# A vision tower's images as straight code, with TensorE's stage-end waits moved to the first matmul that needs them

**Profile.** One profiled execution on the slowest core, in us unless ns is written; L12 is line 12 of the kernel. 1 busy time (PEld: TensorE's weight loads), 2 busy tenths in 40 slices (PEclk: granted clock), 3 DMA queues, 4 the chain that ended last, 5 costly groups with the idle time before them and its releaser, 6 DMA issues.

```text
span 6135.6 us, 101495 instructions
## 1 busy us (share of the span) xinstructions
PE 5165.2 (84%) x35108; PEld 3767.9 (61%) x35108; DVE 3323.9 (54%) x11156; ACT 1643.1 (27%) x3617; POOL 769.8 (13%) x1764
## 2 busy tenths in 40 slices
PE   4788888888888888888888888888888888888567
PEld 3566666666666666666666666666666666665255
DVE  4555555566555555664555556655555555554443
ACT  2232233222322332223223322232233222321100
POOL 1201111111011111110111111101111111000000
PEclk8888899988888999888889898888898988888677
DMA  1000000000000000000000000000000000000000
GB/s 52 4 3 5 3 5 4 5 5 5 3 5 3 5 4 5 5 5 3 5 3 5 4 5 5 5 3 5 3 5 4 5 5 3 3 1 4 24 0 0
DMA packets 19027, 34.42 MB, mean 6 GB/s; under 512 B 3102, under 2 KB 12560, under 8 KB 17856
## 3 DMA queue, kind: packets, MB, share of 16 engines
q1 hardware_dynamic: 10048, 18.85, 1.0%
q10 hardware_dynamic: 8448, 8.42, 0.5%
HBM read 18.78 MB, written 8.50 MB: 4 GB/s over the span
## 4 chain that ended last, share of the span: by engine, by line
PE 61%; DVE 25%; issue 9%; ACT 4%; DMA 0%; DVEq 0%; SPq 0%; POOL 0%; ACTq 0%; POOLq 0%
PE PS L678 60%; DVE t_mtok L1601 3%; DVE t_qkb L1586 2%; DVE t_qk L1471 2%; DVE PS L1480 2%; ACT t_h L1162 1%; DVE t_smalla L1403 1%; DVE t_mtok L1480 1%; DVE t_sq L1572 1%; DVE t_qr L1574 1%; DVE t_rsum L1641 1%; ACT t_qkb L1185 1%; DVE t_y L1499 1%; ACT t_qkb L1189 1%; DVE t_smalla L1404 1%
## 5 line engine op out<-in xcount | busy, mean ns | idle before, releaser
L678 PE MATMUL PS<-t_qk 128*86 128x214 f32 (+2 forms) x3072 | 709.7, 343 | 132.4 <-issue 128.3
L678 PE MATMUL PS<-t_shift,t_identb 128*128 128x256 bf16 (+4 forms) x2592 | 696.1, 270 | 0.0
L678 PE MATMUL PS<-t_qr,t_km 128*128 128x256 f32 x2048 | 647.2, 412 | 17.3 <-ACT t_pqlast L1250 17.3
L678 PEld LDWEIGHTS PS<-t_qk 128*86 128x86 f32 x3072 | 454.8, 183 | 247.0 <-issue 177.8
L1494 DVE SCALAR_TENSOR_TENSOR t_att<-t_relm,PS 86x470 f32<-86x470 f32 x512 | 327.1, 639 | 388.5 <-PE PS L678 349.5
L1202 ACT ACTIVATE t_att<-t_att 86x470 f32<-86x470 f32 x512 | 303.7, 593 | 865.5 <-DVE t_att L1494 828.9
L678 PE MATMUL PS<-t_qkb 128*128 128x256 bf16 (+3 forms) x2560 | 413.6, 289 | 129.9 <-ACT t_qkb L1189 66.9
L1480 DVE CUSTOM_DVE_ANT_0 PS<-PS,t_biasq 86x86 f32<-86x86 f32 (+2 forms) x1536 | 436.0, 352 | 86.7 <-PE PS L678 86.4
L678 PEld LDWEIGHTS PS<-t_qkb 128*86 128x86 bf16 (+2 forms) x2560 | 228.2, 133 | 336.7 <-issue 106.9
L678 PEld LDWEIGHTS PS<-t_qr,t_km 128*128 128x128 f32 x2048 | 349.2, 203 | 118.3 <-issue 25.9
L1628 DVE TENSOR_SCALAR t_km<-t_qr,t_headmask 128x256 f32<-128x256 f32 x512 | 193.8, 409 | 386.2 <-PE PS L678 385.3
(11 more groups left out here) (305 smaller groups left out, 9216.6 us busy)
## 6 DMA issues: line engine op xcount, KB each, us to landing
t_img<-in_x SPq DMA_DIRECT2D x32, 256.0 KB, 2.6
out_tokens<-t_osb ACTq DMA_DIRECT2D x32, 172.0 KB
out_tokens<-t_osb ACTq DMA_DIRECT2D x32, 85.0 KB
t_wq<-in_wq SPq DMA_DIRECT2D x1, 1024.0 KB
t_wo<-in_wo SPq DMA_DIRECT2D x1, 1024.0 KB
t_wq<-in_ew SPq DMA_DIRECT2D x1, 1024.0 KB, 6.9
t_wo<-in_ew SPq DMA_DIRECT2D x1, 1024.0 KB, 9.0
t_biasq<-in_ew SPq DMA_DIRECT2D x1, 1024.0 KB, 12.2
```

Source lines behind the costliest of these rows:

```text
L678: return pe.matmul(o, l, r, start=start, stop=stop, skip_group_check=loose)
```

**Starting point.**

| what | value |
|---|---|
| median of 3 runs | 6124.15 us (6120.77 to 6134.68) |
| span of the profiled execution | 6135.6 us |
| TensorE matmul (PE) busy | 5165.2 us, 84% |
| VectorE (DVE) busy | 3323.9 us, 54% |
| ScalarE (ACT) busy | 1643.1 us, 27% |
| GpSimd (POOL) busy | 769.8 us, 13% |
| chain that ended last | PE 61%, DVE 25%, issue 9%, ACT 4% |
| instructions | 101495 |

**Computes.**

```python
h = _L0_tok_ref(x, ...)                          # three Haar levels, weighed bands, synthesis
h = jnp.concatenate([cls_tok, h], axis=1)        # 257 tokens
h = h + _L0_attn_ref(_layernorm(h), ...)         # 16 heads, 4 kv heads, window 128, alibi
h = h + _L0_ffn_ref(_layernorm(h), ...)          # one fp8-quantized linear layer
h = h + _L1_attn_ref(_layernorm(h), ...)         # 16 heads of 16, q/k norm, rope
h = h + _L1_ffn_ref(_layernorm(h), ...)          # shared expert, and routed experts added to few rows
return h
```

**Modification.** The loop over images becomes a Python loop, so that each round is written out with constants. On TensorE five waits that stood at the ends of parts are gone from there (four for data or banks that VectorE or ScalarE still works on, one for ScalarE's output copies), and waits stand ahead of the first matmuls that write the bank or read the data; ScalarE gets one wait before it writes `h0`.

```diff
-    with eng.Fori(2, NB - 2) as i:
+    for i in range(2, NB - 1):
         a_round(i)
-    a_round(NB - 2)
...
@@ token
                 pe.wait_ge(dots_ready.sem, dots_ready.at(i, 1))
+                if i >= 3:
+                    pe.wait_ge(out_copied.sem, out_copied.at(i - 3, 3))
                 mm(PS[:, 6, 0:10], ones[:, :], dots[:, :]).then_inc(logits_summed.sem, 1)
...
@@ first
                 wait_next(pe, n_rec, rec_ready)
+                if i >= 2:
+                    pe.wait_ge(last_probs.sem, last_probs.at(i - 2, 2))
...
                 m.then_inc(max0_turned.sem, 1)
                 yield
-                pe.wait_ge(shift0_ready.sem, shift0_ready.at(i, 1))
                 yield
...
@@ att0
                         mm(o, qk[:, 8 + 4 * (h % 2) + g, t * TT:(t + 1) * TT], qk[:, j, q0:q0 + qn], True, False)
+                        if h == 0 and t == 0:
+                            pe.wait_ge(shift0_ready.sem, shift0_ready.at(i, 1))
...
                     if j:
                         pe.wait_ge(y0_copied.sem, y0_copied.at(i, j))
+                    elif i >= 2:
+                        pe.wait_ge(n3.src_ready.sem, n3.src_ready.at(i - 2, 1))
...
                 m.then_inc(wo0_done.sem, 1)
                 yield
-                pe.wait_ge(n1.src_ready.sem, n1.src_ready.at(i, 1))
                 yield
...
@@ middle
                 m.then_inc(last_scores.sem, 1)
                 yield
-                pe.wait_ge(last_probs.sem, last_probs.at(i, 2))
                 yield
...
@@ att1
                 def context(g):
+                    if g == 0:
+                        pe.wait_ge(last_probs.sem, last_probs.at(i, 2))
+                        pe.wait_ge(n1.src_ready.sem, n1.src_ready.at(min(i + 1, NB - 1), 1))
+                        if i:
+                            pe.wait_ge(n3.src_ready.sem, n3.src_ready.at(i - 1, 1))
...
                 m.then_inc(proj1_done.sem, 1)
                 yield
-                pe.wait_ge(n3.src_ready.sem, n3.src_ready.at(i, 1))
                 yield
...
@@ last
+                if i:
+                    pe.wait_ge(out_copied.sem, out_copied.at(i - 1, 3))
                 yield from layernorm(n3, i)
...
-                pe.wait_ge(out_copied.sem, out_copied.at(i, 3))
                 yield
...
@@ ScalarE, first
                 act.wait_ge(rec_turned.sem, rec_turned.at(i, 1))
+                if i:
+                    act.wait_ge(n1.src_ready.sem, n1.src_ready.at(i - 1, 1))
```

**Outcome.** New time over old: 0.9731, so faster.

| | before | with the change |
|---|---|---|
| median | 6129.41 us (4 runs, 6120.77 to 6141.78) | 5959.59 us (4 runs, 5946.16 to 5988.52) |
| ratio | | 0.9731, 95% interval 0.9695 to 0.9767 |
| span of the profiled execution | 6135.6 us | 5970.3 us |
| TensorE (PE) busy / span less busy | 5165.2 / 970.4 us | 5147.1 / 823.2 us |
| instructions | 101495 | 93344 |

The kernel is 2.7% faster; the forecast was 5963 us, 5915 to 6030.

The account below looks back on a forecast made before the run. TensorE was taken to set the pace, standing still at the end of every loop round. About 130 us for the stops, 22 us for the matmuls and 9 us for the exponentials sum to 161 us, giving 5963 us (5915 to 6030).

Parts of the forecast that it names:

- the stop at the loop's jump back: TensorE at each round's end: straight code removes the "issue" stop, mean 4.6 us, 28 times, about 130 us.
- the wait for the h3 addition: TensorE at the round's end: the moved wait removes the 0.70 us addition before the stop, inside the 130 us.
- The clock: 56 matmuls after the stop: up to 2.6 us faster, VectorE's layer-norm chains swallow part; 0.8 us a round, 22 us.
- The moved waits: TensorE: h3 wait counted within the 130 us, last token's exponentials 9 us, the other moved waits nothing.
- the last exponentials: TensorE's wait on the last token's exponentials: moving it ends 17.3 us of waits, half credited, 9 us.
- The rival: Straight code's instruction fetch: pieces cost 4.2 us each, twice a round; 118 us net loss, about 6240 us; slower 0.04.

**Why the prediction was right, and which of its terms were not.**

The prediction was 5963 us (5915 to 6030) and the kernel took 5959.59 us. Its mechanism, the stop at the loop's jump back, was right; that the sum met the time to 3 us was luck, since two of its terms were off in opposite directions.

**The main cause.** The loop's jump back on TensorE cost the kernel about 6 us at each of 27 seams (the places where one round ends and the next begins), half as a stop and half as a lower clock behind it; straight code takes that away. The trace of the kernel before shows the jump itself. COMPARE_BRANCH at L152, the line of the loop, took TensorE's sequencer (PEldq in these rows) 3.6 us in the median and 0.08 us the one time that the loop ended; the same loop's branch took VectorE and ScalarE 0.07 us or less, and a branch of TensorE's short loop in the end part 0.2 us (engine, operation, count: ns min/median/max, first and last start in us):

```profile
L152 ACTq COMPARE_BRANCH  x28: 40/45/50, 556.5 to 5290.8; - x28
...
L152 DVEq COMPARE_BRANCH  x28: 60/68/68, 557.5 to 5291.9; - x28
...
L152 PEldq COMPARE_BRANCH  x28: 83/3598/3888, 558.4 to 5292.7; - x28
```

```profile
L1109 PEldq COMPARE_BRANCH  x11: 76/208/233, 5858.4 to 6099.7; - x11
```

With straight code alone the kernel took 0.9723 and 0.9717 of the time before, with both parts 0.9731 and 0.9730; with two rounds in one pass, so 13 jumps instead of 27, it took 0.9864, and rounds that began with a jump took 6.17 us longer than those that did not (175.69 against 169.52 us). 27 x 6.17 = 167 us comes close to the measured gain of 170 us (6129.41 - 5959.59).

**The stop: right in kind, its count off by one.** The prediction read the "issue" entry of TensorE's waits (131.6 us, 28 times) as the loop's seam and took 28 stops of 4.6 us (131.6 / 28 is 4.7). There are 27, since the last pass falls through: 128.3 us, 4.75 us each. The 28th is a stop of 3.3 us in the end part, which straight code keeps. It also counted the wait for the h3 addition into these 130 us, as won by the moved wait. With straight code alone the seam still showed a wait of 0.87 us, and the idle time fell by 95.4 and 112.4 us in two profiles.

**The clock: credited 22 us, mis-sized.** The prediction read that the 56 matmuls behind a seam could run up to 2.6 us faster, and then let VectorE's chains swallow two thirds of that, 0.8 us a round being left. Little of it was swallowed. With straight code alone TensorE's busy time, for the same 35108 matmuls, fell by 72.0 and 51.2 us, and in the kernel with two rounds in a pass a jump made a round's busy time 2.98 us longer. Nearly all of this lies in those 56 matmuls: they took 9.73 us in the mean of the 27 rounds behind a jump, and 7.23 and 7.22 us in the same rounds of straight code alone, 2.5 us a jump or 68 us. In the first 10 us from the h3 addition the granted clock was 0.69 in a round of before and 1.00 in one of straight code.

**The moved waits: credited some 30 us (20 us for the addition, inside the term for the stop, and 9 us for the last exponentials), worth nothing that could be measured.** With the loop kept they left the time at 1.0011 (0.9994 to 1.0028), and on straight code at 0.9730 against 0.9717 without them. The step that failed is the one that took idle time of the busiest engine for time of the kernel. The waits did leave the trace: 27.9 us on the h3 addition and 17.3 us on the last exponentials are in straight code's list, and 0.9 us of them is left in the changed kernel's. But in each of three pairs of profiles TensorE's busy time was longer with them moved, by 53.9, 44.9 and 109.4 us, for the same matmuls at a lower mean clock, against 51.8, 22.8 and 56.7 us less idle time. The lower clock is not an accident of these profiles: with the loop kept it was 0.860 to 0.868 in all ten runs with the waits moved and 0.873 to 0.879 in all thirteen without. Why the clock was lower with these waits moved is not settled; no run here separates it.

**The total was right because two errors cancelled.** The clock gained more than credited and the waits less: 139 us of idle time and 22 us of clock were forecast; in the changed kernel's own profile it was 147.2 and 18.1 us, which looks like the forecast, but the parts alone show that straight code made all of the gain in time that could be measured.

**The rival, that straight code is fetched in pieces at a price each, did not come.** TensorE's instruction queue moved less, 275 packets instead of 341. The 66 packets saved are 2.4 at each of 27 jumps, which fits a loop's start that is fetched again at each jump, as the prediction read from the 5.59 MB; what the packets held, no run shows. The Trainium skill, page "Runtime: NRT & Kernel Launch", section "Instruction fetch mechanics", says that a taken branch to a page outside the window that is held has to fetch its target before the engine goes on, while straight code is fetched ahead; this trace agrees, with a branch of 3.8 us in the 4.2 us of "issue" behind an h3 addition at a jump, and 0.14 us at a seam of straight code.

**What was ruled out beside it.** The register arithmetic of the loop's waits (the changed kernel runs 8151 instructions fewer) cost nothing visible: with two rounds in one pass of the loop, a round without a jump took 167.62 us where a round of straight code at the same clock of 0.94 took 167.55 us, and the means of such rounds were 169.52 us against 169.91 and 169.14 us. And the other engines' jumps hardly matter: with straight code on TensorE alone the ratio was 0.9748 against 0.9723 with it on all engines. VectorE was back 2.28 us after its addition, of which 1.40 us is a wait that straight code has too, and TensorE had scores of its own to compute.

**What to carry to other kernels.**

Where the busiest engine's list of waits has an entry with no releaser that comes once per pass of a hardware loop, look how long the branch at the loop's line takes on that engine. If it is long, write that engine's loop out, or put several rounds in one pass: half the jumps gave half the gain here, and straight code on the one engine that sets the pace gave nearly all. Idle time that a moved wait takes from an engine with a varying clock is not yet time won: look at the sum of idle and busy time, and time the part alone.

**What the runs showed of the hardware that was not expected.**

- The same jump costs the engines very different times. TensorE's next instruction came 3.7 us in the mean after the start of its branch, with one round in the body (2247 instructions of TensorE) and with two (4473). VectorE's branch took 0.07 us, but its next instruction came 2.8 to 3.1 us after it (549 instructions). ScalarE's came after 0.26 us with one round in the body (208 instructions) and after 2.4 to 2.7 us with two (390), so there the body's length does matter. A jump of ScalarE's with one round in the body, then one with two (branch, then the next instruction: ns, start in us):

```profile
L152 ACTq COMPARE_BRANCH  x1: 45/45/45, 3184.9 to 3184.9; - x1
L152 ACTq FUSED_REGOPS  x1: 50/50/50, 3185.2 to 3185.2; - x1
```

```profile
L152 ACTq COMPARE_BRANCH  x1: 45/45/45, 2109.5 to 2109.5; - x1
...
L152 ACTq FUSED_REGOPS  x1: 68/68/68, 2111.9 to 2111.9; - x1
```

- The stop that a jump makes depends on what stands ahead of it: 4.75 us behind TensorE's wait for the h3 addition, 2.5 us where that wait was moved. The Trainium skill, page "Advanced Engine Details and Errata", section "Control Flow Timing", gives about 108 ns for a compare-and-branch; TensorE's measured 83 ns where the loop ended, 208 ns in the short loop and 3598 ns at the loop over images, more than thirty times the page's figure.
- A short loop shows no such stop. The routed rounds at the end are a loop of 168 TensorE instructions a pass, and its branch took at most 0.23 us.
- The clock alone moves a round of straight code by 11 us. Two rounds of the changed kernel, with the same work and idle times of 17.58 and 17.74 us (window, us, busy us and count by engine, granted clock, DMA share, GB/s):

```profile
1564.75:1739.84 175.09, 157.51 (x1067) 115.37 (x1066) 98.34 (x341) 50.46 (x112) 24.16 (x55) 0.87 0.01 4
...
2074.98:2238.86 163.88, 146.14 (x1068) 107.21 (x1067) 98.13 (x340) 50.44 (x112) 24.20 (x55) 0.95 0.02 4
```

Before, 27 rounds lay between 173.97 and 179.07 us. The runs of the changed kernel differ with the clock as well, from 5946.16 us at 0.888 to 5988.52 us at 0.878, so small gains in idle time could not be read from single runs.
